# First group's matrices loaded and scaled in four parts on two DMA queues, and the loops over groups written out

### What is the reference?

```python
def token_mixer(A, B, C, log_dt, L=512):        # A: 64 heads of complex 64x64
    dt = exp(log_dt)
    half = dt / 2
    A_back, A_fwd = I - half * A, I + half * A
    dB = dt * solve(A_back, B)
    dA = solve(A_back, A_fwd)
    x, A_ = dB[..., None], dA
    while x.shape[-1] < L:                       # Krylov by doubling
        x = concat([x, einsum('hnm,hml->hnl', A_, x)])
        A_ = A_ @ A_
    return einsum('chn,hnl->chl', C, x).real
```

### What was edited?

For the first group, each stream of four heads gets its own loads and its own semaphore (first_in). SyncE issues the column form and the upper half of the row form of each stream; ScalarE issues the two swapped lower halves, two streams before and two after its activation for dt. GpSimd scales the first group stream by stream and raises set_up by one after each, so TensorE's first product of stream s waits for s + 1; the later groups are scaled whole, as before, and raise it by four. The copy of b gets a semaphore of its own (b_ready), on which TensorE waits in the round "b". The Fori loops of GpSimd, ScalarE, VectorE and TensorE become Python loops, so semaphore targets are constants, and three increments of a spare semaphore (gate) go away on GpSimd.

```diff
@@ -139,6 +139,8 @@
 
     block = ctx.enter_context(nc.Block())
     LOADS, STORES = 4 * 16, 4 * 16
+    first_in = each("first_in")
+    b_ready = sem("t_b_ready")
 
     @block.sync
     def _(sp):
@@ -158,7 +160,9 @@
 
         sp.dma_start(raw_dt[:, :], log_dt.to_broadcast([128, H])).then_inc(const_in, 16)
         sp.dma_start(ident[:, :], ident_in).then_inc(const_in, 16)
-        load(0)
+        for s in range(STREAMS):
+            sp.dma_start(raw_col[:, heads[s], :], a_col[heads[s], :, :].rearrange("h p m -> p h m")).then_inc(first_in[s], 16)
+            sp.dma_start(raw_tr[0:64, heads[s], :], a_row[heads[s], :, :, :].rearrange("h m r n -> m h (r n)")).then_inc(first_in[s], 16)
         fp4.start(sp)
         fp4.load(sp, 0, 0)
         fp4.load(sp, 0, 1)
@@ -171,7 +175,7 @@
         ternary.load(sp, 0, 1)
         for gi in range(GROUPS):
             if gi < GROUPS - 1:
-                sp.wait_ge(set_up, gi + 1)
+                sp.wait_ge(set_up, STREAMS * gi + STREAMS)
                 load(gi * GH + GH)
             for at in SLOTS:
                 j, k = FP4_AT.get(at, (0, 0))
@@ -197,18 +201,21 @@
         pool.wait_ge(dt_ready, 1)
         link(P.tensor_scalar(half_all[:, :], dt[:, :], 0.5, None, ALU.mult))
         link(P.tensor_scalar(halfs_all[:, :], half_all[:, :], sign[:, :], None, ALU.mult))
-        with pool.Fori(0, GROUPS) as gi:
+        for gi in range(GROUPS):
             hs = bass.ds(gi * GH, GH)
-            pool.wait_ge(raw_in, LOADS * gi + LOADS)
             pool.wait_ge(taken, STREAMS * gi + STREAMS)
-            pool.sem_inc(gate, 1)
-            P.tensor_tensor(e_col[:, :, :], raw_col[:, :, :], spread(half_all[:, hs], N), ALU.mult)
-            P.tensor_tensor(e_tr[:, :, 0:64], raw_tr[:, :, 0:64], spread(halfs_all[:, hs], N), ALU.mult)
-            P.tensor_tensor(e_tr[:, :, 64:128], raw_tr[:, :, 64:128], spread(half_all[:, hs], N), ALU.mult)
+            for part in (heads if gi == 0 else [slice(0, GH)]):
+                of = slice(gi * GH + part.start, gi * GH + part.stop)
+                if gi == 0:
+                    pool.wait_ge(first_in[part.start // SUB], LOADS)
+                else:
+                    pool.wait_ge(raw_in, LOADS * gi)
+                P.tensor_tensor(e_col[:, part, :], raw_col[:, part, :], spread(half_all[:, of], N), ALU.mult)
+                P.tensor_tensor(e_tr[:, part, 0:64], raw_tr[:, part, 0:64], spread(halfs_all[:, of], N), ALU.mult)
+                P.tensor_tensor(e_tr[:, part, 64:128], raw_tr[:, part, 64:128], spread(half_all[:, of], N), ALU.mult).then_inc(set_up, 1 if gi == 0 else STREAMS)
             P.tensor_copy(half[:, :], half_all[:, hs])
             pool.wait_ge(bc_in, 32)
-            pool.sem_inc(gate, 1)
-            P.tensor_copy(b[:, :], raw_b[:, hs]).then_inc(set_up, 1)
+            P.tensor_copy(b[:, :], raw_b[:, hs]).then_inc(b_ready, 1)
             for s in range(STREAMS):
                 pool.wait_ge(result[s], gi + 1)
             pool.wait_ge(c_signed, 1)
@@ -221,9 +228,18 @@
     def _(act):
         for s in range(STREAMS):
             act.sem_inc(result[s], 1)
+
+        def load_swapped(s):
+            act.dma_start(raw_tr[64:128, heads[s], 0:64], a_row[heads[s], :, 1, :].rearrange("h m n -> m h n")).then_inc(first_in[s], 16)
+            act.dma_start(raw_tr[64:128, heads[s], 64:128], a_row[heads[s], :, 0, :].rearrange("h m n -> m h n")).then_inc(first_in[s], 16)
+
+        load_swapped(0)
+        load_swapped(1)
         act.wait_ge(const_in, 32)
         nc.scalar.activation(dt[:, :], raw_dt[:, :], ACT.Exp).then_inc(dt_ready, 1)
-        with act.Fori(0, GROUPS) as gi:
+        load_swapped(2)
+        load_swapped(3)
+        for gi in range(GROUPS):
             def take_tr(s, n):
                 hs = heads[s]
                 act.wait_ge(tr_done[s], TRS * gi + (n + 1))
@@ -303,10 +319,10 @@
             if at in QUANTISE_AT:
                 ternary.quantise(dve, turn, *QUANTISE_AT[at])
 
-        with dve.Fori(0, GROUPS // 2) as turn:
+        for turn in range(GROUPS // 2):
             group(turn, turn, sums)
         ternary.means(dve, tt[0][:, 0, :])
-        with dve.Fori(0, GROUPS // 2) as turn:
+        for turn in range(GROUPS // 2):
             group(turn + GROUPS // 2, turn, quantised)
 
     @block.tensor
@@ -327,10 +343,12 @@
                 if r:
                     pe.wait_ge(emptied[s], OUTS * gi + r)
                 else:
-                    pe.wait_ge(set_up, gi + 1)
+                    pe.wait_ge(set_up, s + 1 if gi == 0 else STREAMS * gi + STREAMS)
                     pe.wait_ge(result[s], gi + 1)
                 if r - 1 in TURNED:
                     pe.wait_ge(tr_ready[s], TRS * gi + (TURNED.index(r - 1) + 1))
+                if kind == "b":
+                    pe.wait_ge(b_ready, gi + 1)
                 if kind == "g row" and n == 1:
                     pe.wait_ge(g_ready, gi + 1)
                 if kind == "g column":
@@ -363,10 +381,10 @@
                     product(s + 2, r)
                     turn(s, r)
 
-        with pe.Fori(0, GROUPS // 2) as turn:
+        for turn in range(GROUPS // 2):
             group(turn)
         ternary.total_of(pe, tt[0][:, 0, :])
-        with pe.Fori(0, GROUPS // 2) as turn:
+        for turn in range(GROUPS // 2):
             group(turn + GROUPS // 2)
 
 
```

### What did one profiled run look like?

How to read it: one execution, slowest core, us unless ns; L and a number is a source line. 1 busy time by engine, 2 the same in 40 slices (tenths; PEclk the granted TensorE clock), 3 DMA queues, 4 the chain that set the end, 5 groups by cost and what they waited for, 6 DMA issues and landing times. The chain is left out here.

```text
span 1454.5 us, 25427 instructions
## 1 busy us (share of the span) xinstructions
PE 1263.1 (87%) x8668; PEld 803.5 (55%) x8684; DVE 848.8 (58%) x1800; ACT 677.5 (47%) x1311; POOL 526.6 (36%) x577
## 2 busy tenths in 40 slices
PE   4988989989948998499998999899998529999993
PEld 4877978979724444244544444455454325666661
DVE  2576567775749996325467767786858762222220
ACT  2665556655627777133343455344523324444441
POOL 2131121401117786122334344445436212444342
PEclk9899799897969999699999999999999859999997
DMA  8236236242142221233223333435317533565542
GB/s 180 75 94 152 76 88 139 80 109 65 48 120 70 90 80 65 64 114 101 66 80 102 117 111 118 134 104 181 110 37 303 199 133 93 135 143 107 116 84 39
DMA packets 98430, 157.26 MB, mean 108 GB/s; under 512 B 26784, under 2 KB 56992, under 8 KB 97696
## 3 DMA queue, kind: packets, MB, share of 16 engines
q1 hardware_dynamic: 89776, 122.43, 28.7%
q0 software_dynamic: 8128, 18.88, 7.2%
q10 hardware_dynamic: 432, 14.68, 2.5%
HBM read 111.91 MB, written 44.04 MB: 107 GB/s over the span
## 5 line engine op out<-in xcount | busy, mean ns | idle before, releaser
L355 PE MATMUL t_pp<-t_px,t_tr 128*128 128x128 f32 (+7 forms) x1408 | 209.7, 298 | 5.0 <-ACT t_tr L232 2.0
L355 PEld LDWEIGHTS t_pp<-t_px,t_tr 128*128 128x128 f32 x1408 | 191.2, 211 | 27.1 <-issue 18.4
L230 ACT COPY t_tr<-t_tt 64x512 f32<-64x512 f32 x176 | 101.8, 578 | 116.4 <-PE t_tt L322 112.7
L2014 PE MATMUL e_up<-f_arena,e_xTt 128*128 (+1 forms) x576 | 136.8, 316 | 4.4 <-ACT e_xTt L2075 4.4
L1576 PE MATMUL f_gate<-w_arena,f_arena 128*128 128x512 f16 x528 | 123.2, 384 | 1.4 <-DVE w_arena L1177 1.4
L1576 PE MATMUL f_up<-w_arena,f_arena 128*128 128x512 f16 x528 | 121.2, 379 | 1.4 <-DVE f_o L1192 1.0
L2111 DVE SCALAR_TENSOR_TENSOR e_hid<-e_up,e_sl 128x352 f32<-128x352 f32 x36 | 18.9, 524 | 174.5 <-PE e_up L2014 154.8
L322 PE MATMUL t_tt<-t_ident,t_px 128*64 128x128 f32 x704 | 113.8, 287 | 0.0
L1986 POOL DMA_INDIRECT out_dram<-e_y,e_token x36 | 56.4, 1566 | 129.8 <-DMA out_dram<-e_y,e_token 75.2
L1361 POOL TENSOR_TENSOR w_arena<-f_hid,w_arena 128x512 f16<-128x512 f32 x44 | 52.2, 1187 | 124.2 <-ACT w_arena L1452 124.2
L2014 PE MATMUL e_up<-w_arena,e_xTt 128*128 (+1 forms) x288 | 91.0, 316 | 0.0
(11 more groups left out here) (320 smaller groups left out, 2740.0 us busy)
## 6 DMA issues: line engine op xcount, KB each, us to landing
a_raw<-in_ternary_in SPq DMA_DIRECT2D x48, 352.0 KB, 3.4
r_route<-in_w SPq DMA_DIRECT2D x32, 352.0 KB, 3.3
w_part<-w_part SPq DMA_DIRECT2D x64, 176.0 KB, 2.0
f_words<-in_fp_words SPq DMA_DIRECT2D x24, 352.0 KB, 3.0
w_arena<-h SPq DMA_DIRECT2D x32, 256.0 KB, 2.9
w_part<-w_part SPq DMA_DIRECT2D x48, 128.0 KB, 1.8
f_arena<-w_part ACTq DMA_DIRECT2D x1, 5632.0 KB, 17.5
w_arena<-w_part ACTq DMA_DIRECT2D x1, 5632.0 KB, 31.0
```

The costliest lines, as they stand in the source:

```text
L230: nc.scalar.copy(tr[0:64, hs, :], tt[s][0:64, :, :])
L355: last = nc.tensor.matmul(o, left, right, start=True, stop=True)
L2014: last = nc.tensor.matmul(up[p][own, half, 0:F], xT[p][:, xpart * KD + k, own], w1[wp][:, bass.ds(w + at, F)], start=(n == 0), stop=(n == ...
```

### How fast was the old version?

| | us |
|---|---|
| time, median of 3 runs (1459.14 to 1462.29) | 1461.53 |
| time of the profiled execution | 1456.26 |
| span of the profiled execution | 1454.5 |
| TensorE busy in the span (87%) | 1263.1 |
| TensorE busy from 0 to 20 us | 0.00 |
| TensorE busy from 20 to 30 us | 9.74 |
| TensorE busy from 30 to 120 us (first group) | 80.48 |
| TensorE busy from 120 to 217 us (second group) | 89.97 |
| last ScalarE copy of a result of the mixer starts at | 410.7 |

### What did the forecast say?

The prediction took C's arrival and VectorE's sign change to bound the first group's start. From 1461.5 us it took 3.3 us for the start and 0.7 us for the loops, giving 1457.5 us, between 1452 and 1463.

### Did it help?

Change in run time: -0.63%.

The changed kernel took 1451.73 us (median of 10 runs, 1445.22 to 1455.12) against 1460.34 us of the kernel before, timed beside it (10 runs, 1454.59 to 1468.36): a ratio of 0.9937, 95% interval 0.9917 to 0.9958, so 0.4 to 0.8% faster. A second timing gave 1451.02 us against 1457.04 us, a ratio of 0.9962 (0.9945 to 0.9980). The ratios and their intervals are estimated from all runs of both kernels, so they can differ a little from the quotient of the two medians. The profiled execution after took 1451.36 us, its span is 1449.3 us, 5.2 us less than the 1454.5 us of before.

A forecast was written before the change was run, and what follows sets the result against it.

The forecast's parts named there:

- Faster was right: Whole kernel: faster by over 0.2%, chance 0.60, against 0.25 for within 0.2% and 0.15 for slower by over 0.2%.
- VectorE's sign change of C would end the start: First group: VectorE's first instruction, 1.29 us, starts only when C has landed at 18.73 us and holds its first eviction.
- the size of the start, 3.3 us: First 30 us: gain taken as 3.3 us, between 2.4 us and 4.3 us, depending on when the fast rate comes.
- C was left to arrive as before: First group's load of C: still lands at 18.73 us, as the bytes queued ahead of it stay the same.
- 2.3 us forecast: VectorE's first eviction in the first group: moves from 22.27 us to about 20.0 us.
- the 4.3 us: TensorE's first transposes in the first group: move from 25.44 us to about 21.1 us, 4.3 us earlier.
- the fast rate would come at the same moment as before: TensorE's early transposes, 1.06 us slow against 0.60 us fast: with the fast rate unmoved, the gain is only 2.4 us.
- The credit of 0.7 us for the loops: Written-out loops: constant wait values shorten the issue gaps of TensorE's weight loads, 22.8 us in 70, by 0.7 us.
- the fear of code fetches: Strongest way to slower: written-out code must be fetched for groups 1 and 3 too, giving 1467.0 us.
- the feared 9.5 us more: Groups 1 and 3: cost of fetch stalls at every fourth of their 19 rounds, 9.5 us before the 4.0 us gained.
- the prediction's own remark that most follow those copies: TensorE's weight-load gaps put down to issue: most follow ScalarE's copies, not register arithmetic, so only 0.7 us was credited.
- The feared stalls of 1.0 us: Written-out code of groups 1 and 3: one fetch stall of 1.0 us, the longest issue gap, at every fourth round.

### Why was the prediction right in its mechanism and short in its size?

**The main cause of the outcome is the earlier start of the first group.** TensorE's first transposes start at 20.07 us instead of 25.44, 5.37 us earlier, and the four transposes of 0.60 us (the fast rate) at 24.78 instead of 30.16. That is 0.37% of 1458 us. With the loads and the scaling by stream kept and the loops put back where they can stand the kernel took 1449.81 us, a ratio of 0.9958 (0.9940 to 0.9976); with only the loops written out it took 1459.73 us, 1.0017 (0.9991 to 1.0043).

**Faster was right, by more than forecast.** The forecast was 1457.5 us, 4.0 us below the 1461.5 us it started from, with a range of 1452 to 1463. The kernel took 1451.73 us, just below the range, at a ratio of 0.9937, where the kernel before took 1460.34 us beside it. A second timing gave 1451.02 us and 0.9962, some 5.5 us less, with the interval 0.9945 to 0.9980. The two intervals overlap from 0.9945 to 0.9958. Loops put back gave 0.9958, and a first product held until all four streams were scaled gave 0.9955. The 5.4 us of the trace are inside three of these four intervals; the first timing lies higher, by about 3 us. At the end of the mixer the lead is 6.6 us in the first profile of the changed kernel and 5.9 us in the second, near the 5.4 us of the start within the scatter there. Whether 1 or 2 us come from something behind the start stays open, since points there move by about 5 us from run to run with the granted clock.

**That VectorE's sign change of C would end the start was right.** VectorE empties the products, and ahead of that it negates half of the large input C, which has to land first. The prediction said that the products would be done early and then wait for C. In the trace they start at 8.46 us and TensorE then idles 5.86 us until VectorE's first evictions. With C loaded ahead of the FP4 weights the sign change starts 2.71 us earlier and the first transposes 2.73 us earlier; with the first product held back 6.06 us they do not move. So it is not TensorE's early start as such that pays: the products of three streams, 5.35 us, have only to be over before VectorE is free at 19.2 us, instead of starting at 20.26.

**The step that failed is the size of the start, 3.3 us, in two of its terms.**
- C was left to arrive as before, at 18.73 us, because the bytes queued ahead of it stay the same. It arrived at 17.96 us, and between 17.84 and 18.00 in the four other profiles with both queues and C in its place, against 18.73 and 18.96 in the two kernels with one queue. Its load was issued at 9.86 us instead of 11.63, and the DMA share of the first 20 us, 0.89 before, rose to 1.00. ScalarE's queue had taken eight of the sixteen matrix loads, yet SyncE had issued the last of its own at 6.75 us, against 6.82 before; what got shorter is the issue of the small load of the FP4 shifts behind them, 0.60 us instead of 2.30. Why it did is not shown: no run loaded the four parts on SyncE alone. By the Trainium skill ("DMA: Bandwidth & Descriptors", section "Issuing engines are not separate DMA queues") issuing on more engines saves only the sequencer's time, as all run on the same 16 DMA engines. The trace agrees: 1.77 us saved at issue became 0.77 us at landing. With this the first eviction moved 3.09 us (22.27 to 19.18), not the 2.3 us forecast, and the first transposes, 0.89 us behind it where 1.1 us had been assumed, moved 5.37 us, not 4.3.
- Of the 4.3 us only 3.3 were credited, for fear that the fast rate would come at the same moment as before. In the changed kernel it came 5.38 us earlier. In a second profile of it the third set of transposes was still slow (1.06 us at 25.10) and the fourth, now fast, started at 26.96 us, 4.5 us ahead of before. So none of the earlier start was given back in one profile, and 0.8 of 5.3 us in the other.

**The number that the sum started from was high as well.** The 1461.5 us are the median of three runs. The kernel before took 1460.34 us with seven more runs, and 1457.87 us (33 runs) and 1457.04 us (23 runs) beside the later kernels, while the changed kernel repeated within 0.7 us. The 5.4 us of the start taken from 1457.04 and 1457.87 us give 1451.6 and 1452.5 us; taken from 1461.5 us they give 1456.1 us, inside the range. That the time fell below the range is thus owed more to the starting number, some 4 us, than to the forecast gain, 1.4 us short. The further 3 us of the first timing, too, stand on the side of the kernel before; why it was slower there is not known.

**The credit of 0.7 us for the loops was not borne out, and the fear of code fetches was wrong.** With the loops alone written out the ratio was 1.0017 (0.9991 to 1.0043): 0.7 us are too little for that timing to exclude, but 3 us less and the feared 9.5 us more both lie outside. The issue gaps of TensorE's weight loads, on which the credit rested, were 22.8 us in 70 gaps before and are 26.9 us in 88 after; with the gaps that the profile of before puts down to ScalarE's copies (4.0 us in 17) they were 26.8 us in 87. So the written-out loops took nothing from them, in keeping with the prediction's own remark that most follow those copies. The feared stalls of 1.0 us in newly fetched code did not come: the longest issue gap of the weight loads behind the start is 0.6 us, although the fetches grew from 1.00 to 1.20 MB.

**b's own semaphore is a needed part.** The small input b lands with C, and its copy released the first product in the kernel before. With TensorE waiting for b again, the first product starts at 18.32 us and the first transposes at 23.47 us: 2.0 us of the 5.4 us are left. The time of that run, 1453.9 us at 0.9966 (0.9945 to 0.9987), does not by itself separate it from the change. Loads on two queues with the whole group scaled at once were not tried. An estimate from the rows: the last of the loads held GpSimd until 12.54 us, and three operations on the whole group took 5.6 us before (13.25 to 18.86), so the first product could start at some 18.2 us, about where waiting for b puts it. By this estimate the scaling by stream is needed as well, though TensorE's start by stream is not.

### What carries over to other kernels?

When an early stage is started sooner, look for the in-order engine that has to take its output: here a sign change that waits for a late, large load stands first in VectorE's program, and it decides what an 11.8 us earlier first product is worth (5.4 us). The gain was larger than VectorE's own move (3.1 us), because work that stood between the wait and the next step was slid into time in which nothing else could go on. Writing out the loops bought nothing and cost nothing that could be measured; do it for the freedom it gives. A gain of 0.3% wants many runs of both kernels, the one before above all: runs of one kernel spread over 9 to 19 us here, and the median of three that the forecast started from was 3.7 to 4.5 us above those of 33 and 23.

### What was not expected of the hardware?

The slow matmul rate at the start does not show in the granted clock. In the kernel before it reads 1.00 from 20 to 30 us, while four transposes take 1.06 us and their weight loads 0.82 us, against 0.60 and 0.44 us from 30 us on; later, from 55 to 67 us, it reads 0.59 and the weight loads take 0.81 us again:

```profile
20.00:30.00 10.00, 9.74 (x47) 9.52 (x48) 3.83 (x10) 2.21 (x6) 0.82 (x3) 1.00 1.05 171
...
25.23 0.82 PEld L322 LDWEIGHTS t_tt<-t_ident,t_px 128*64 128x64 f32 x4
...
30.05 0.44 PEld L322 LDWEIGHTS t_tt<-t_ident,t_px 128*64 128x64 f32 x4
...
63.66 0.81 PEld L322 LDWEIGHTS t_tt<-t_ident,t_px 128*64 128x64 f32 x4
```

The Trainium skill ("TensorE: Matmul & The Clock Gate", section "Wait — 56ns, not 53.3ns?") gives the engine two clocks, 1.2 and 2.4 GHz; the factor of 1.9 between the weight loads agrees with these two levels, and the reading of 1.00 at the start does not, so the durations decide.

When the fast rate comes is not tied to the first product. With products from 20.26 us on and no pause it came at about 30 us, with products from 14.52 us at about 24.5 us, and with products from 8.46 us and a pause of 5.86 us at 24.8 us in one run and between 25.1 and 27.0 us in another. Loading C earlier moved the first transposes to 17.34 us, but not the fast rate: the fourth set of transposes, at 25.63 us, still took 0.78 us.
